# Second cross-attention: the probabilities' scale moved from GpSimd to VectorE, the output bias folded into the value matrix, VectorE's turn reordered

### Which function is being tuned?

```python
def _L1_xattn_ref(q, kv, Wq, Wk, Wv, Wo, bo):
    qh = (q @ Wq).reshape(B, N, 16, 64).transpose(0, 2, 1, 3)
    kh = (kv @ Wk).reshape(B, M, 16, 64).transpose(0, 2, 1, 3)
    vh = (kv @ Wv).reshape(B, M, 16, 64).transpose(0, 2, 1, 3)
    scores = jnp.einsum('bhnd,bhmd->bhnm', qh, kh) * scale
    attn = jax.nn.softmax(scores, axis=-1)
    out = jnp.einsum('bhnm,bhmd->bhnd', attn, vh)
    out = out.transpose(0, 2, 1, 3).reshape(B, N, 1024)
    return out @ Wo + bo

x = x + _L0_ffn_ref(_layernorm(x), ...)                  # experts, 4 of 16 per token, and a shared one
x = x + _L1_xattn_ref(_layernorm(x), ctx_512, ...)       # the stage changed
x = x + _L1_ffn_ref(_layernorm(x), L1_ffn_Wr, ...)       # top 2 of 8
```

### What was edited?

VectorE multiplies the exponentials by the reciprocal sums itself. Its turn is put in another order: the output's normalise first, then the additions, the maximum, the input's normalise, the subtraction, the residual addition with its statistics, then sum, reciprocal and scale, and the logits last. The residual stays in a ring of four `cnorm.x` buffers instead of being written to `g.X` with the bias by GpSimd; the bias, divided by the 16 heads, is added to each row of `B1` by GpSimd between the gathers of the first experts' stage (each head's probabilities sum to one).

```diff
 stage_tiles1, gpsimd:
                         cnorm.pool(pool, t, t % 2)
-                        pool.wait_ge(s_x0, t + 1)
-                        nc.gpsimd.tensor_tensor(g.X[:, t, :], cnorm.x[:, t % 2, :], g.bias_rows[:, 3 * C:4 * C], ALU.add)\
-                            .then_inc(s_bias, 1)
...
                         norm.pool(pool, t, t % 2)
-                    t = j - 2
-                    if 0 <= t < NT:
-                        pool.wait_ge(s_rd, t + 1)
-                        softmax_scale(nc, ex, rden, s_nrm, t % 2)
 stage_tiles1, vector:
                     _, comb, new, _, pv, lg = items
+                    if lg:
+                        t, r, _ = lg
+                        dve.wait_ge(norm.s_rstd, t + 1)
...
+                        normalise(nc, norm, xn, r % 2).then_inc(s_xn, 1)
                     if comb:
...
-                            if e == 1 and lg:
...
-                                normalise(nc, norm, xn, r5 % 2).then_inc(s_xn, 1)
...
-                            dst = g.X[:, t, :] if e < K - 1 else cnorm.x[:, r % 2, :]
+                            dst = g.X[:, t, :] if e < K - 1 else cnorm.x[:, r % HELD, :]
...
-                        softmax_max(nc, dve, sc, mx, ex, s_mx, s_sub, t, r % 2)
+                        nc.vector.tensor_reduce(mx[:, r % 2, :], s3, AX.X, ALU.max).then_inc(s_mx, 1)
                     if comb:
...
-                        normalise(nc, cnorm, cn, r % 2).then_inc(s_cn, 1)
+                        normalise(nc, cnorm, cn, r % 2, r % HELD).then_inc(s_cn, 1)
+                    if new:
...
+                        nc.vector.tensor_tensor(ex[:, r % 2, :, :], s3, mx[:, r % 2, :].unsqueeze(2).broadcast_to([P, H, S]),
+                                                ALU.subtract).then_inc(s_sub, 1)
+                    if pv:
+                        t, r, b = pv
+                        dve.wait_ge(s_o, t + 1)
...
+                        nc.vector.tensor_tensor(norm.x[:, r % 2, :], cnorm.x[:, r % HELD, :], o_ps[:, :C], ALU.add).then_inc(s_x, 1)
+                        norm.vector(dve, t, r % 2, s_x)
                     if new:
                         t, r, _ = new
                         dve.wait_ge(s_ex, t + 1)
                         softmax_sum(nc, dve, ex, den, rden, s_den, s_rd, t, r % 2)
+                        dve.wait_ge(s_rd, t + 1)
+                        nc.vector.tensor_tensor(ex[:, r % 2, :, :], ex[:, r % 2, :, :],
+                                                rden[:, r % 2, :].unsqueeze(2).broadcast_to([P, H, S]), ALU.mult).then_inc(s_nrm, 1)
                     if lg:
...
-                    if pv:
...
-                        dve.wait_ge(s_bias, t + 1)
...
-                        nc.vector.tensor_tensor(norm.x[:, r % 2, :], g.X[:, t, :], o_ps[:, :C], ALU.add).then_inc(s_x, 1)
-                        norm.vector(dve, t, r % 2, s_x)
 stage_experts of the first layer:
+            share, s_share = sb("bias_share", [P, C]), sem("bias_share")
...
+                    pool.wait_ge(s_share, 1)
                     for t in range(first, N):
                         gather(t)
+                        if t - first < B * PAIRS:
+                            b, a = divmod(t - first, PAIRS)
+                            nc.gpsimd.tensor_tensor(g.B1[:, b, a, :], g.B1[:, b, a, :], share[:, :], ALU.add)
...
+                    nc.scalar.activation(share[:, :], g.bias_rows[:, 3 * C:4 * C], ACT.Copy, scale=1.0 / H).then_inc(s_share, 1)
```

More of the change, by code:

```diff
@@ L881, with __init__ @@
 class TileNorm:
-    def __init__(self, nc, g, sb, sem, name):
+    def __init__(self, nc, g, sb, sem, name, held=2):
         self.nc, self.g = nc, g
-        self.x = sb(name + "_x", [P, 2, C])
+        self.x = sb(name + "_x", [P, held, C])
         self.st6, self.mv = sb(name + "_st6", [P, 2, 6]), sb(name + "_mv", [P, 2, 2])
@@ L889, in __init__, with vector @@
         self.s_halves, self.s_mv, self.s_ve, self.s_rstd = (sem(f"{name}_{n}") for n in ("halves", "mean_var", "var_eps", "rstd"))
-    def vector(self, dve, t, k, s_x):
+    def vector(self, dve, t, k, s_x, at=None):
         dve.wait_ge(s_x, t + 1)
-        self.nc.vector.bn_stats(self.st6[:, k, :], self.x[:, k, :]).then_inc(self.s_halves, 1)
+        self.nc.vector.bn_stats(self.st6[:, k, :], self.x[:, k if at is None else at, :]).then_inc(self.s_halves, 1)
         dve.wait_ge(self.g.s_eps, 1)
@@ L923, in softmax_scale, with normalise @@
         .then_inc(s_nrm, 1)
-def normalise(nc, norm, dst, k):
-    return nc.vector.tensor_scalar(dst[:, k, :], norm.x[:, k, :], norm.mv[:, k, 0:1], norm.rstd[:, k, :], ALU.subtract, ALU.mult)
+def normalise(nc, norm, dst, k, at=None):
+    return nc.vector.tensor_scalar(dst[:, k, :], norm.x[:, k if at is None else at, :], norm.mv[:, k, 0:1], norm.rstd[:, k, :], ALU.subtract, ALU.mult)
 def stage_tiles0(nc, g, wr):
@@ L1156, in stage_tiles1 @@
 def stage_tiles1(nc, g, wr, weights):
-    W, E, K, R = H * S, MOE1.experts, MOE0.top, 2
+    W, E, K, R, HELD = H * S, MOE1.experts, MOE0.top, 2, 4
     sorted_y = g.sorted_y[MOE0.name]
@@ L1177, in stage_tiles1 @@
         xT = sb("xT", [P, 2, CC, P])
-        cnorm, norm = TileNorm(nc, g, sb, sem, "cnorm"), TileNorm(nc, g, sb, sem, "norm")
+        cnorm, norm = TileNorm(nc, g, sb, sem, "cnorm", HELD), TileNorm(nc, g, sb, sem, "norm")
         c_ps, sc, tr, o_ps, x_ps, l_ps = ps("c"), ps("sc", W), [ps(f"tr{j}") for j in range(2)], ps("o"), ps("x"), ps("l")
         s_dsum, s_acc, s_x0, s_cn, s_ct, s_ce = (sem(n) for n in ("dense_added", "acc", "x0", "cn", "c_transposed", "cT"))
-        s_sc, s_mx, s_sub, s_ex, s_den, s_rd, s_nrm, s_tr, s_ev, s_o, s_bias, s_x = (sem(n) for n in (
-            "scores", "max", "shifted", "exp", "den", "rden", "probs", "transposed", "eT", "out", "bias_added", "added"))
+        s_sc, s_mx, s_sub, s_ex, s_den, s_rd, s_nrm, s_tr, s_ev, s_o, s_x = (sem(n) for n in (
+            "scores", "max", "shifted", "exp", "den", "rden", "probs", "transposed", "eT", "out", "added"))
         s_xn, s_xt, s_xe, s_lg, s_lo = (sem(n) for n in ("xn", "x_transposed", "xT", "logits", "logits_out"))
@@ L1335, in turn @@
                     _, comb, new, _, pv, lg = items
+                    if lg:
+                        t, r, _ = lg
+                        dve.wait_ge(norm.s_rstd, t + 1)
+                        if after(t, 2):
+                            dve.wait_ge(s_xt, t - 1)
+                            dve.wait_ge(s_stored[r % 2], (t - r % 2) * 8)
+                        normalise(nc, norm, xn, r % 2).then_inc(s_xn, 1)
                     if comb:
@@ L1341, in turn @@
                         for e in range(K):
-                            if e == 1 and lg:
[L1343 to L1347, removed]
-                                normalise(nc, norm, xn, r5 % 2).then_inc(s_xn, 1)
                             if e > 0:
                                 dve.wait_ge(s_acc, n.n)
-                            if e == K - 1 and after(t, 2):
-                                dve.wait_ge(s_bias, t - 1)
-                            dst = g.X[:, t, :] if e < K - 1 else cnorm.x[:, r % 2, :]
+                            dst = g.X[:, t, :] if e < K - 1 else cnorm.x[:, r % HELD, :]
                             last = nc.vector.scalar_tensor_tensor(dst, got[:, r % R, e, :], g.WK[:, t, e:e + 1], g.X[:, t, :],
@@ L1358, in turn @@
                         last.then_inc(s_x0, 1)
[L1359 to L1365, removed]
+                        cnorm.vector(dve, t, r % 2, s_x0, r % HELD)
                     if new:
                         t, r, _ = new
+                        s3 = sc[:, :].rearrange("p (h s) -> p h s", h=H)
                         dve.wait_ge(s_sc, t + 1)
-                        if after(t, 2):
-                            dve.wait_ge(s_tr, 2 * t - 2)
-                        softmax_max(nc, dve, sc, mx, ex, s_mx, s_sub, t, r % 2)
+                        nc.vector.tensor_reduce(mx[:, r % 2, :], s3, AX.X, ALU.max).then_inc(s_mx, 1)
                     if comb:
@@ L1376, in turn @@
                             dve.wait_ge(s_ct, t - 1)
-                        normalise(nc, cnorm, cn, r % 2).then_inc(s_cn, 1)
+                        normalise(nc, cnorm, cn, r % 2, r % HELD).then_inc(s_cn, 1)
+                    if new:
+                        t, r, _ = new
+                        if after(t, 2):
+                            dve.wait_ge(s_tr, 2 * t - 2)
+                        dve.wait_ge(s_mx, t + 1)
+                        nc.vector.tensor_tensor(ex[:, r % 2, :, :], s3, mx[:, r % 2, :].unsqueeze(2).broadcast_to([P, H, S]),
[3 more added lines that the diff above has]
+                        dve.wait_ge(s_o, t + 1)
+                        if after(t, 2):
+                            dve.wait_ge(s_kept[r % 2], (t - r % 2) * 8)
+                        nc.vector.tensor_tensor(norm.x[:, r % 2, :], cnorm.x[:, r % HELD, :], o_ps[:, :C], ALU.add).then_inc(s_x, 1)
+                        norm.vector(dve, t, r % 2, s_x)
```

(10 more changed lines are left out.)

### Where does the old version spend its time?

One profiled execution on the slowest core, in us unless ns is written; L12 is line 12 of the kernel. 1 busy time (PEld: TensorE's weight loads), 2 busy tenths in 40 slices (PEclk: granted clock), 3 DMA queues, 4 the chain that ended last, 5 costly groups with the idle time before them and its releaser, 6 DMA issues. The chain is left out here.

```text
span 1230.9 us, 17022 instructions
## 1 busy us (share of the span) xinstructions
PE 967.5 (79%) x4852; PEld 614.2 (50%) x4853; DVE 584.9 (48%) x1393; ACT 432.5 (35%) x979; POOL 566.4 (46%) x703
## 2 busy tenths in 40 slices
PE   2466888878589969589999956788884399999994
PEld 2223333433367756366666633555553156666662
DVE  5343455554477748822222226888783522322221
ACT  2123455556145447434444421221220122222221
POOL 0414444433145530504444437777741546566552
PEclk9768999989699988679999988999997599999998
DMA  4326133330100012024545444322213513322333
GB/s 154 96 71 215 53 80 87 85 82 3 38 10 23 18 55 109 17 83 131 134 129 130 131 136 135 109 86 79 72 43 128 195 31 48 49 43 44 50 40 89
DMA packets 61224, 101.84 MB, mean 83 GB/s; under 512 B 12176, under 2 KB 50000, under 8 KB 60496
## 3 DMA queue, kind: packets, MB, share of 16 engines
q1 hardware_dynamic: 45152, 71.23, 18.1%
q0 software_dynamic: 15872, 29.54, 12.2%
q10 hardware_dynamic: 144, 0.38, 0.1%
HBM read 70.44 MB, written 32.57 MB: 84 GB/s over the span
## 5 line engine op out<-in xcount | busy, mean ns | idle before, releaser
L1961 DVE COPY el_hT<-el_h 128x128 f32<-128x128 f32 (+1 forms) x136 | 55.7, 410 | 310.6 <-PE el_h L1911 310.6
L1786 POOL DMA_INDIRECT el_xg<-rows_l,FROM x120 | 115.2, 960 | 126.5 <-PE el_x L1893 112.8
L1880 PE MATMUL el_gu<-gate_up_sb_l,el_xT 128*128 x320 | 146.4, 601 | 1.8 <-ACT el_xT L1933 1.8
L1927 ACT ACTIVATE el_sil<-el_gu 128x128 f32<-128x128 f32 (+1 forms) x136 | 50.5, 371 | 229.3 <-PE el_gu L1880 229.3
L580 ACT ACTIVATE sa_pT<-sa_ps_unit 128x512 f32<-128x512 f32 (+1 forms) x176 | 91.8, 559 | 109.9 <-PE sa_ps_unit L463 109.7
L1880 PE MATMUL el_gu<-shared_weights,el_xT 128*128 x384 | 110.9, 412 | 11.1 <-issue 7.5
L331 POOL TENSOR_SCALAR_AFFINE_SELECT sa_pT<-sa_pT 128x256 f32<-128x256 f32 (+1 forms) x96 | 45.5, 482 | 133.4 <-ACT sa_pT L580 133.4
L638 DVE CUSTOM_DVE_ANT_0 sa_masked<-sa_ps_s,sa_mask 128x384 bf16<-128x384 f32 (+1 forms) x128 | 75.1, 620 | 39.8 <-PE sa_ps_s L448 39.8
L463 PE MATMUL sa_ps_unit<-sa_stack 99*128 99x512 bf16 (+3 forms) x256 | 64.5, 309 | 37.2 <-DMA sa_stack<-sa_mrow 36.9
L1880 PEld LDWEIGHTS el_gu<-shared_weights,el_xT 128*128 128x128 f32 x384 | 66.6, 193 | 49.1 <-issue 43.8
L1880 PEld LDWEIGHTS el_gu<-gate_up_sb_l,el_xT 128*128 128x128 f32 x320 | 58.5, 193 | 61.3 <-issue 61.3
(11 more groups left out here) (235 smaller groups left out, 1923.1 us busy)
## 6 DMA issues: line engine op xcount, KB each, us to landing
sorted_y_l<-el_yg SPq DMA_DIRECT2D x96, 128.0 KB, 2.5
split_keys<-sa_parts SPq DMA_DIRECT2D x16, 384.0 KB, 2.5
sa_stack<-split_keys SPq DMA_DIRECT2D x32, 192.0 KB
shared_weights<-gate_up_l SPq DMA_DIRECT2D x1, 4352.0 KB, 13.9
sa_stack<-split_keys SPq DMA_DIRECT2D x32, 128.0 KB
rows_l<-x_xn SPq DMA_DIRECT2D x32, 128.0 KB, 1.7
shared_weights<-down_l SPq DMA_DIRECT2D x8, 512.0 KB, 3.9
down_sb_l<-down_l SPq DMA_DIRECT2D x1, 2176.0 KB, 8.6
```

The costliest lines, as they stand in the source:

```text
L1786: nc.gpsimd.indirect_dma_start(xg[:, t % R, :], None, g.rows[m.name], bass.IndirectOffsetOnAxis(ap=g.FROM[:, t - first:t - first + 1], axi ...
L1880: last = nc.tensor.matmul(gu_ps[r % 2][:, n:n + w], xT[:, r % 2, c, :], gate_up[:, e_mid, c, n:n + w], start=c == 0, stop=c == CC - 1)
```

### What were the times without the change?

| what | value |
|---|---|
| median of 3 runs | 1230.13 us (1226.92 to 1235.45) |
| profiled execution, its time / span | 1232.65 / 1230.9 us |
| PE, DVE, POOL, ACT busy of the span | 79%, 48%, 46%, 35% |
| stage changed, first to last start of the `B1` product | 764.6 to 937.9 us, 16 tiles |
| first experts, window 700 to 710 us | PE 9.24 us busy, POOL 4.72 us in 5 gathers, DVE 2.50 us |

### Faster or slower?

Faster: a run takes 2.3% less time than it did.

| what | before | after |
|---|---|---|
| median | 1230.39 us (1226.92 to 1235.45, 4 runs) | 1202.86 us (1202.04 to 1203.95, 4 runs) |
| ratio, 95% interval | | 0.9768 (0.9744 to 0.9791) |
| span of the profiled execution | 1230.9 us | 1202.2 us |
| first to last start of the `B1` product | 764.6 to 937.9 us, 173.3 us | 763.1 to 909.3 us, 146.2 us |
| steady turn, from one maximum to the next | 11.82 us (10 turns from 778.02 us) | 9.81 us (9 turns from 774.11 us) |

The kernel is 27.5 us faster, and 173.3 - 146.2 = 27.1 us of that lie in the changed stage. The forecast was 1218.5 us, between 1206 and 1231: the right side, less than half the size, and the time outside the range.

The account below looks back on a forecast made before the run. The prediction took VectorE, with TensorE close to it, to bound a turn of 10.8 us: 13 us saved over about 15 turns, 1.5 us given back, 1230.1 - 13 + 1.5 = 1218.6 us; expected 1218.5 us, between 1206 and 1231.

Parts of the forecast that it names:

- VectorE's own chain sets the turn: Second cross-attention: VectorE is busy or waits shortly through the whole 11.7 us turn; the change leaves it some 10.5 us.
- a gather loop through GpSimd: Second cross-attention: rstd, bias addition, gathers, landing, additions and statistics form a loop as long as VectorE's turn, falling to about 9 us.
- the normalise was held by GpSimd's scale: Second cross-attention: the output's normalise of 1.92 us under GpSimd's 2.01 us scale should take about 0.4 us alone, saving 1.5 us.
- 1.2 us on for the scale on VectorE: Second cross-attention: the scale of 1024 columns added to VectorE's turn, taken as the subtraction's 1.22 us.
- the idle time the new order closes: Second cross-attention: the wait for the exponentials before the sum, 0.8 us a turn, is filled by the residual addition and statistics.
- the forecast's 15 turns: Second cross-attention: 0.8 to 0.9 us saved in each of about 15 turns, 13 us in all.
- a floor of 10.8 us set by TensorE: Second cross-attention: TensorE needs some 10.2 us a tile, near VectorE's 10.5 us, so a turn of 10.8 us is expected.
- 1 to 2 us for the 32 bias additions by GpSimd: First experts' stage: 32 bias additions of 0.72 us make GpSimd nearly full but not the bound, costing 1 to 2 us.

### Why the forecast had the side right and the size wrong

**The main cause.** The gain comes first from where VectorE does the residual addition and its statistics. Moved in front of the softmax sum, with nothing else changed, they took the kernel from 1233.84 to 1211.79 us (ratio 0.9833, 0.9800 to 0.9866). With the scale on VectorE, the bias folded, the ring of four and otherwise the old order, that block in its old place gave a ratio of 0.9953 and a turn of 11.39 us, and in its new place 0.9755 and 9.79 us; the granted clock was 1.00 in the steady turns of both. Moving the scale, folding the bias and the ring of four, in the old order, brought 0.9953 together. The two parts nearly add up: 1.7% and 0.5% alone, 2.3% for the whole change.

**What held: VectorE's own chain sets the turn.** The forecast took VectorE as the bound, with a gather loop through GpSimd as long as it. With the scale taken off GpSimd and put on VectorE, and nothing else changed, GpSimd had 1.9 us less to do in a turn of 11.8 us, but the kernel gained only 0.5%, and GpSimd waited longer for VectorE's statistics. After the change VectorE waits 0.8 us in nine turns. The gather loop was close behind: with the residual addition moved and nothing else changed, VectorE waited 0.7 us a turn for gathered rows.

**What held: the normalise was held by GpSimd's scale.** The output's normalise on VectorE fell from 1.96 to 0.40 us once the scale was gone. The forecast took 1.5 us off and 1.2 us on for the scale on VectorE (it measured 1.225 us), net 0.3 us a turn or 4 to 5 us; the scale moved alone gained 5.3 us in the old order (0.2 us a turn at first, 0.5 later), and giving it back to GpSimd in the new order cost about 4 us. With the normalise written in a form with two tensor inputs it was held for 2.12 us and the time stayed (0.9994): the hold depends on what GpSimd does at that time. The Trainium skill, "SBUF — State Buffer", section "Who interferes with whom", describes such an exclusive hold between the two engines, and this case's traces agree: 1.56 to 2.12 us beside GpSimd's scale of 1.9 us, 0.40 us without it.

**The step that failed: the idle time the new order closes was priced as 0.8 us a turn.** The forecast counted one wait, that for the exponentials before the sum. The trace of the kernel before has five on VectorE, 15.2 us over ten turns: 7.8 for the exponentials, 4.0 for the output's rstd from GpSimd, and 3.4 before the first addition and the residual addition. Moving the residual addition in front of the sum closes the second wait too, because its statistics are then ready 2.8 us before the normalise that needs their rstd, instead of 1.1 us. After the change 0.1 us a turn is left, so 1.4 us went instead of 0.8. Over the forecast's 15 turns the missed 0.6 us are 9 us.

**The second step that failed: a floor of 10.8 us set by TensorE.** The forecast summed the busy times of TensorE's groups of matmuls to 10.2 us a tile and raised the turn from VectorE's 10.5 to 10.8 us because two engines would be close; over its 15 turns that withheld some 4 us. The turn fell to 9.81 us. TensorE was busy 8.9 us a turn and still waited 0.9 us before each scores product. The sum was too high for two reasons that the traces show. The rows of groups that follow one another overlap by some 0.15 us: after the change the router's product ran until 824.88 us and the transposes behind it began at 824.73, and the six groups of a turn add up to 9.7 us where TensorE was busy 8.9. And in the kernel before, some products with `B1` ran at the lower level of the granted clock, 1.2 GHz, for part of their time (0.50 of full speed from 824 to 826 us; a matmul of that product took 419 ns in the mean, and 386 ns after the change). The forecast also took 117 records of the scores product for an incomplete count of 128; the other 11 were there, ahead of the 754 us at which its rows began.

**A cost that was not there.** The forecast had set aside 1 to 2 us for the 32 bias additions by GpSimd in the first experts' stage. They took 0.73 us each, GpSimd was busy 34.59 of 40 us (560 to 600 us) where it had been 18.88, and the stage's length stayed at 193.2 us.

**The account of a turn.** Waits 1.4 us and the held normalise 1.56 us off, the scale 1.15 us on from start to start: 1.8 us, of the 11.82 - 9.81 = 2.01 us measured. The last 0.2 us fall in the later turns: over four turns from the third maximum on, with the granted clock at 1.00 in both kernels, the turn is 1.84 us shorter (11.46 and 9.62 us), and over the seven behind them 2.08 us (11.96 and 9.88 us). In these the clock was mostly 0.93 before and 1.00 after, but the clock does not look like the cause: with the normalise in its other form and nothing else changed, two late turns took 11.84 and 12.17 us at a granted clock of 1.00. What makes the late turns of the kernel before longer stays open. In the whole stage, 25.5 of the 27.5 us lie between the first and the last tile's maximum (169.2 us before, 143.7 us after). Whether the ring and the folded bias have a worth of their own in the new order stays open: with the scale on GpSimd and the residual addition in its new place the ratios with and without them are 0.9800 (0.9781 to 0.9818) and 0.9833 (0.9800 to 0.9866), which overlap. The traces give a hint that they have one: without them VectorE waited 7.4 us in some ten turns for gathered rows, with them not at all. But those two runs differ in the rest of VectorE's order too.

### What carries over to other kernels?

When one engine's program sets the turn, list every wait of that engine over the steady turns and sum them: that sum, and not the largest line, is the most that a better order can win by closing waits, and a second loop can come up behind it. Look for a block whose inputs are long ready and whose result another engine must work on, and put it where the engine waits; it can close the wait it stands in and the one that follows from its result. Before a second engine is taken as a floor, take its busy time from stretches of the trace, not from a sum over groups.

### What did the runs show of the hardware?

A VectorE instruction of 0.40 to 0.48 us took 1.6 to 2.1 us when it ran beside GpSimd's `tensor_tensor` of 1.9 us: the normalise as `tensor_scalar` (1.56 and 1.92 us), the normalise as `scalar_tensor_tensor` (2.12 us), and an addition as `scalar_tensor_tensor` (1.68 us). Not every VectorE instruction was held: in the kernel before, the sum, which reads one tensor, kept its 1.22 us beside a `tensor_tensor` of GpSimd, and GpSimd's instruction kept its mean of 0.74 us:

```profile
852.24 1.22 DVE L916 TENSOR_REDUCE x_den<-x_ex 128x16 f32<-128x1024 f32 x1 [0.80 <-ACT x_ex L1329]
852.85 0.74 POOL L1234 TENSOR_TENSOR X<-X,x_got 128x256 f32<-128x256 f32 x1
```

Beside GpSimd's gathers of 1.0 us the normalise was not held either (0.40 us at 848.76, with a gather from 848.72, in the run with the residual addition moved). The same scale of 128 x 1024 fp32 took 1.9 us on GpSimd and 1.225 us on VectorE, there also beside gathers.
